# Causal mask of a flash-style attention: a TensorE product on the scores replaced by a VectorE minimum on the probabilities

## The edit

The mask products go, and with them the bf16 table. After the exponential, VectorE takes the minimum of the probabilities' 128x128 corner of both heads of a buffer with a table that holds 3e38 where a key counts and 0 where it comes later, in place. This stands at the head of VectorE's `weigh`, for the step whose product with V TensorE does at the same event, and that product waits in a diagonal step for the two minima (`clipped`) in place of the two exponentials.

```diff
--- before.py
+++ after.py
@@ -1292,6 +1292,7 @@
 C_WIDTHS = [QW] * QBLOCKS + [LAST]
 C_STEPS = sum(map(len, SPANS))
 C_BEFORE = [sum(map(len, SPANS[:q])) for q in range(BLOCKS + 1)]
+C_DIAGONALS = sum(d for spans in SPANS for _, d in spans)
 C_BANKED = ("xt", "qkv", "turn", "sums", "ot", "proj")
 
 
@@ -1354,7 +1355,7 @@
     return events, fill
 
 
-def causal_attention(nc, src, x2, base, w_qkv, w_out, norm_col, cos, sin, later_in, later_t_in, ident_in):
+def causal_attention(nc, src, x2, base, w_qkv, w_out, norm_col, cos, sin, later_in, kept_in, ident_in):
 
 
 
@@ -1372,8 +1373,7 @@
         sem = lambda name: sem_(f"{tag}_{name}")
         ident = sb("ident", [P, P])
         ident_b = sb("ident_b", [P, P], BF16)
-        later, later_t, diagonal = (sb(n, [P, P]) for n in ("later", "later_t", "diagonal"))
-        later_b = sb("later_b", [P, P], BF16)
+        later, kept, diagonal = (sb(n, [P, P]) for n in ("later", "kept", "diagonal"))
         wqkv, wo, ncol = sb("wqkv", [C, 2 * C]), sb("wo", [C, C]), sb("ncol", [C, 1])
         tcos, tsin = sb("tcos", [P, TILES, CD]), sb("tsin", [P, TILES, CD])
         half = sb("half", [P, UP])
@@ -1416,6 +1416,7 @@
              "rstd2_ready", "xn_ready", "norm2_ready", "k_part_ready", "k_most_ready", "product_ready", "root_ready", "bound_part_ready",
              "bound_most_ready", "flag_ready", "slots_ready", "gen_slots_ready", "gen_ready", "gen_out", "gen_step", "row_scores",
              "row_read", "row_step"))
+        clipped = sem("clipped")
         stored = [sem(f"stored{u}") for u in range(2)]
         tile_view = lambda t, b: t[b].rearrange("(t p) c -> p t c", p=P)
         fills = ([(half[:, :], -0.5), (acc_sb[:, :], 0.0), (qkt[0][:, 0, 0:QW], 0.0)] + [(t[:, :, :, CD:CD + 1], 1.0) for t in v]
@@ -1423,7 +1424,7 @@
                  + [(t[:, :, CH:CN, 6 * CD:6 * CD + 3], 1.0) for t in slots])
         FILLS = len(fills)
         tables = ((ident[:, :], ident_in), (wqkv[:, :], w_qkv), (wo[:, :], w_out), (ncol[:, :], norm_col),
-                  (later[:, :], later_in), (later_t[:, :], later_t_in), (tcos[:, :, :], cos.rearrange("(t p) d -> p t d", p=P)),
+                  (later[:, :], later_in), (kept[:, :], kept_in), (tcos[:, :, :], cos.rearrange("(t p) d -> p t d", p=P)),
                   (tsin[:, :, :], sin.rearrange("(t p) d -> p t d", p=P)))
         CONSTS = 16 * len(tables)
         ROW_CHUNKS = [(t, h, k0, min(k0 + QW, t * P + keys_of(t))) for t in range(TILES) for h in range(CH)
@@ -1444,6 +1445,10 @@
 
         def step_of(p, q, t):
             return C_STEPS * p + C_BEFORE[q] + t
+
+        def clips_to(p, q, t):
+
+            return 2 * (p * C_DIAGONALS + sum(d for spans in SPANS[:q] for _, d in spans) + sum(d for _, d in SPANS[q][:t + 1]))
 
         def place(k):
 
@@ -1525,7 +1530,6 @@
                 dve.wait_ge(consts, START + CONSTS)
                 dve.wait_ge(filled, START + FILLS)
                 vec.tensor_copy(ident_b[:, :], ident[:, :]).then_inc(ident_b_ready, 1)
-                vec.tensor_copy(later_b[:, :], later_t[:, :]).then_inc(ident_b_ready, 1)
 
                 def centre(b, j):
                     tiles = up_tiles(j)
@@ -1731,6 +1735,16 @@
                 def weigh(p, q, t):
 
                     nb = p * BLOCKS + q - 1
+                    k = step_of(p, q, t) - 1 if p < B else C_STEPS * B - 1
+                    if k >= 0:
+                        p_, q_, t_ = place(k)
+                        first, diagonal_ = SPANS[q_][t_]
+                        if diagonal_:
+                            keys, corner = keys_of(t_), min(P, C_WIDTHS[q_] - first)
+                            for half_ in range(2):
+                                at = pb[(2 * k + half_) % PROBS][0:keys, :, first:first + corner]
+                                dve.wait_ge(exp_done, START + 2 * k + half_ + 1)
+                                vec.tensor_tensor(at, at, kept[0:keys, 0:corner].unsqueeze(1).to_broadcast([keys, 2, corner]), ALU.min).then_inc(clipped, 1)
                     if t == 0 and nb >= 0:
                         width = C_WIDTHS[nb % BLOCKS]
                         dve.wait_ge(weighed, START + step_of(p, q, t))
@@ -1760,7 +1774,7 @@
                 mm = nc.tensor
                 pe.wait_ge(consts, START + CONSTS)
                 pe.wait_ge(filled, START + FILLS)
-                pe.wait_ge(ident_b_ready, START + 2)
+                pe.wait_ge(ident_b_ready, START + 1)
                 mm.matmul(acc[:, :], qkt[0][:, 0, 0:P], qkt[0][:, 0, 0:QW], start=True, stop=True).then_inc(zeroed_acc, 1)
 
                 def xt(b, j):
@@ -1852,10 +1866,6 @@
                         for h in (2 * half_, 2 * half_ + 1):
                             ins = mm.matmul(ring[0:keys, n % RING, h % 2, first:width], qkt[p % 2][:, CH + h // 2, t * P:t * P + keys],
                                             qkt[p % 2][:, h, QW * q + first:QW * q + width], start=True, stop=True)
-                            if diagonal_:
-                                corner = min(P, width - first)
-                                ins = mm.matmul(ring[0:keys, n % RING, h % 2, first:first + corner], ident_b[:, 0:keys], later_b[:, 0:corner],
-                                                start=False, stop=True, skip_group_check=True)
                         ins.then_inc(scores_ready, 1)
 
                 def weigh(p, q, t):
@@ -1868,7 +1878,10 @@
                     keys, width = keys_of(t), C_WIDTHS[q]
                     if t == 0:
                         pe.wait_ge(acc_copied, START + p * BLOCKS + q)
-                    pe.wait_ge(exp_done, START + 2 * k + 2)
+                    if diagonal_:
+                        pe.wait_ge(clipped, START + clips_to(p, q, t))
+                    else:
+                        pe.wait_ge(exp_done, START + 2 * k + 2)
                     pe.sem_inc(taken, 1)
                     for h in range(CH):
                         probs = pb[(2 * k + h // 2) % PROBS]
@@ -2233,7 +2246,7 @@
     seq0, seq1, x2, base = (dram(n, (B, SEQP, C)) for n in ("seq0", "seq1", "x2", "base"))
     tower(nc, a, tokens, padded, seq0, seq1)
     causal_attention(nc, seq1, x2, base, a["f_qkv"], a["f_out"], a["f_norm1"], a["cos"], a["sin"], a["later"],
-                     a["later_t"], a["ident"])
+                     a["kept"], a["ident"])
     experts(nc, x2, base, out, a["e_w1"], a["e_w2"], a["e_w3"], a["selector"], a["router"],
             a["f_norm2"], a["rank"], a["ident"])
 
@@ -2306,7 +2319,7 @@
     out["cos"] = np.cos(np.concatenate([angles, angles], 1)).astype(f)
     out["sin"] = np.concatenate([-np.sin(angles), np.sin(angles)], 1).astype(f)
     out["later"] = np.triu(np.full((P, P), -1e30, f), 1)
-    out["later_t"] = out["later"].T
+    out["kept"] = np.triu(np.full((P, P), 3e38, f))
     out["cls"] = a["cls_tok"].reshape(1, C)
     out["zeros"] = np.zeros((SEQP - SEQ, C), f)
     return {k: np.ascontiguousarray(v) for k, v in out.items()}
```

## The computation

```python
h = _rmsnorm(x, ln1_w)
q = (h @ wq.T).reshape(Bx, Tx, NH, HD).transpose(0, 2, 1, 3)      # NH = 4, HD = 16
k = (h @ wk.T).reshape(Bx, Tx, NKV, HD).transpose(0, 2, 1, 3)     # NKV = 2
v = (h @ wv.T).reshape(Bx, Tx, NKV, HD).transpose(0, 2, 1, 3)
q = q * cos + _rotate_half(q) * sin
k = k * cos + _rotate_half(k) * sin
k, v = jnp.repeat(k, NREP, axis=1), jnp.repeat(v, NREP, axis=1)
scores = jnp.einsum('bhtd,bhsd->bhts', q, k) / jnp.sqrt(jnp.float32(HD))
causal = jnp.tril(jnp.ones((Tx, Tx), dtype=bool))
scores = jnp.where(causal[None, None], scores, jnp.float32(-1e+30))
att = jax.nn.softmax(scores, axis=-1)
y = jnp.einsum('bhts,bhsd->bhtd', att, v).transpose(0, 2, 1, 3).reshape(Bx, Tx, Cx)
```

## Baseline

| what | value |
|---|---|
| median of 3 runs | 15184.48 us (15180.42 to 15188.07) |
| the profiled execution's own time | 15180.49 us |
| its span | 15178.4 us |
| TensorE busy | 13022.5 us (86%) |
| ScalarE busy | 11346.1 us (75%) |
| VectorE busy | 6332.0 us (42%) |
| causal attention in the span | about 11,617 to 13,442 us |
| in 12,000 to 12,500 us | TensorE 448.86, ScalarE 343.04, VectorE 246.55 us busy; granted clock 0.90 |

### Its profile

How to read it: one execution, slowest core, us unless ns; L and a number is a source line. 1 busy time by engine, 2 the same in 40 slices (tenths; PEclk the granted TensorE clock), 3 DMA queues, 4 the chain that set the end, 5 groups by cost and what they waited for, 6 DMA issues and landing times. The chain is left out here.

```text
span 15178.4 us, 277018 instructions
## 1 busy us (share of the span) xinstructions
PE 13022.5 (86%) x106548; PEld 4487.7 (30%) x106722; DVE 6332.0 (42%) x15439; ACT 11346.1 (75%) x14144; POOL 980.1 (6%) x1070
## 2 busy tenths in 40 slices
PE   5689989989998998999899899988776989887778
PEld 3432222323222332323233232321112333332222
DVE  5554443434344343334343333421004455436666
ACT  0078888898888889898988989899994666642222
POOL 1110000000000000000000000000001000000000
PEclk7699999999999999999999999999997898888888
DMA  0000000000000000000000000000000000010000
GB/s 17 14 8 9 10 9 9 5 12 9 8 5 13 7 7 12 8 8 6 13 8 7 12 8 8 7 8 5 1 1 11 16 12 16 12 23 13 13 13 6
DMA packets 519226, 148.13 MB, mean 10 GB/s; under 512 B 513939, under 2 KB 517566, under 8 KB 517974
## 3 DMA queue, kind: packets, MB, share of 16 engines
q1 hardware_dynamic: 492646, 124.36, 3.8%
q10 hardware_dynamic: 25328, 6.43, 0.2%
HBM read 71.92 MB, written 59.04 MB: 9 GB/s over the span
## 5 line engine op out<-in xcount | busy, mean ns | idle before, releaser
L1278 ACT ACTIVATE probs<-ring 128x898 f32<-128x898 f32 (+1 forms) x11200 | 9326.8, 942 | 1038.6 <-PE ring L1229 1013.8
L1213 PE MATMUL acc<-probs,v 128*5 128x449 f32 x44800 | 5353.1, 546 | 753.3 <-ACT probs L1278 678.0
L1229 PE MATMUL ring<-qt,kt 32*128 32x449 bf16 (+1 forms) x22400 | 2259.9, 362 | 155.7 <-ACT probs L1278 147.4
L1229 PEld LDWEIGHTS ring<-qt,kt 32*128 32x128 bf16 (+1 forms) x22400 | 635.9, 91 | 4549.0 <-ACT probs L1278 3733.6
L1908 ACT ACTIVATE ca_probs<-ca_ring 128x1024 f32<-128x1024 f32 (+4 forms) x1744 | 1267.2, 781 | 586.5 <-PE ca_ring L1853 402.1
L1213 PEld LDWEIGHTS acc<-probs,v 128*5 128x5 f32 x44800 | 709.7, 85 | 2175.4 <-issue 2109.5
L2218 ACT ACTIVATE moe_gate<-moe_ps_a 128x512 f32<-128x512 f32 (+1 forms) x616 | 339.9, 552 | 922.3 <-PE moe_ps_w L2179 922.3
L1875 PE MATMUL ca_acc<-ca_probs,ca_v 128*17 128x512 f32 (+4 forms) x6976 | 739.0, 499 | 29.5 <-issue 27.9
L1853 PE MATMUL ca_ring<-ca_qkt 128*128 128x512 bf16 (+4 forms) x3315 | 725.2, 332 | 35.6 <-ACT ca_probs L1908 18.5
L613 POOL TENSOR_TENSOR arena<-arena,hm 128x392 f32<-128x392 f32 x512 | 438.6, 887 | 4354.1 <-DVE arena L708 4311.8
L2178 PE MATMUL moe_ps_a<-moe_f,moe_w_whole 64*128 64x512 f32 (+1 forms) x1232 | 661.6, 618 | 29.5 <-DVE moe_hid L2109 23.5
(11 more groups left out here) (355 smaller groups left out, 12380.9 us busy)
## 6 DMA issues: line engine op xcount, KB each, us to landing
ca_x<-seq SPq DMA_DIRECT2D x16, 800.0 KB, 5.5
w_x<-tokens SPq DMA_DIRECT2D x512, 12.2 KB
tokens<-arena SPq DMA_DIRECT2D x512, 12.2 KB
w_x<-padded SPq DMA_DIRECT2D x512, 12.2 KB
padded<-arena SPq DMA_DIRECT2D x512, 12.2 KB
x<-seq SPq DMA_DIRECT2D x8, 800.0 KB, 5.4
moe_x<-x SPq DMA_DIRECT2D x8, 800.0 KB, 5.4
moe_acc<-base SPq DMA_DIRECT2D x8, 800.0 KB, 5.4
```

The source lines that it names most:

```text
L1213: ins = mm.matmul(acc[32 * h:32 * h + D + 1, 0:WIDTHS[qb]], v[b % 2][0:keys_of(t), t, 4 * hg + h, :], probs[0:keys_of(t), h % 2, 0:WIDTHS[ ...
L1229: ins = mm.matmul(ring[0:keys_of(t), n % RING, h % 2, 0:WIDTHS[qb]], kt[s % 2][rows, t * P:t * P + keys_of(t)], qt[s % 2][rows, qb * WIDE: ...
L1278: sc.activation(pb[n % PROBS][0:keys_of(t), :, 0:width], ring[0:keys_of(t), n % RING, :, 0:width], ACT.Exp).then_inc(exp_done, 1)
```

## Measured

Run time went up by 1.6%.

| | median | against before |
|---|---|---|
| before | 15182.45 us (15180.33 to 15188.07) | |
| after | 15423.38 us (15412.6 to 15436.07) | 1.0158 (95% interval 1.0141 to 1.0176) |

What follows compares the result with a forecast made beforehand. In the causal attention ScalarE's exponentials and TensorE were taken to share the limit. 175 steps at about 1.3 us, +228 us, less about 45 us for masks, gave +185 us: 15,370 us, range 15,220 to 15,520 us.

Steps and rivals of the forecast that it cites:

- mask products: Causal attention, TensorE: 800 removed, four in each of 200 diagonal steps, 0.06 us each; 48 us at most, about 45 in the sum.
- The direction and the mechanism: Diagonal steps: slower, as the product with V waits for minima behind VectorE's side work; slower by over 0.2% had chance 0.80.
- The cost of a diagonal step with side work beside it: Causal attention, 175 diagonal steps outside the last image: about 1.3 us more each.
- Beside the turning: Diagonal steps whose side work is a turn: product with V starts about 12,242.4 instead of 12,240.81 us, 1.6 us later.
- Beside the embedding: Diagonal steps with embedding as side work: product with V 3.1 us later at first, perhaps 1 to 1.5 us at following ones.
- The sum: Whole kernel: +228 us for 175 steps, less about 45 us for the masks, giving +185 us, 15,370 us.
- the minima with all waits for them: Causal attention: 175 diagonal steps at about 1.3 us, +228 us.
- The last image: Its 25 diagonal steps, with almost no side work, should gain their 0.2 us each.
- VectorE's extra work as such: Two minima per diagonal step, about 0.75 us a pair, 150 us in all on a half idle engine; place matters more.

## Afterwards

### Why the time rose, and what the prediction had right and wrong

The main cause: in a diagonal step the product with V now waits for two minima that VectorE reaches only after its share of the side work, and the next scores and exponentials stand behind that product. It is shown from two sides. With the same minima run beside the path, so that the product did not wait for them, the kernel took 15,205 us, 1.0008 of before, against 15,423 us, 1.0158: the wait is 228 us (about 198 to 258). With the minima moved ahead of the side work in VectorE's order, work and wait unchanged, it took 15,229 us: 197 us back. Minima of one partition and one query, left in the same place, still cost 198 us over a kernel without any mask (15,358 against 15,160 us).

The balance, one part taken after the other: mask products gone, -26 us (from the kernel without any mask); the minima's work in VectorE's queue, +38 us (the minima beside the path, over the kernel without any mask); the product's wait for them, +228 us (the rest); together +240 us.

Point by point:

- The direction and the mechanism, a product that waits for minima behind VectorE's side work, were forecast and hold. 15,370 us was forecast with 15,220 to 15,520 us; it became 15,423 us. It came from the order of the work in single steps of the timeline; that VectorE is busy for only 42% of the span says nothing of when it can answer.
- The cost of a diagonal step with side work beside it was put at 1.3 us. In the six middle images the loss was 35.5 us each, and 37.8 us with the 2.3 us that the mask products give back, over 25 steps: 1.5 us. Beside the turning 1.6 us was forecast, and the block of queries whose four diagonal steps meet it lost 6.5 us, 1.6 us a step. Beside the embedding 3.1 us was forecast for a first step and 1 to 1.5 us for the following ones. The block that meets the middle of the embedding lost 11.2 us, 2.8 us a step, the one that meets its start 4.6 us, the one that meets its end 0.6 us. The two blocks beside the finish of the preceding image, for which no price of its own was given, lost 7.1 and 5.5 us. That the mean of 1.3 us came near is in part luck: the single prices missed in both directions.
- The sum had no term for TensorE's clock. In the stage the granted clock fell from 0.91 to 0.85, TensorE's two levels being 1.2 and 2.4 GHz, and TensorE was busy for 73 us more though 800 products had left. In the 14 us of the fourth image's first diagonal block (12,393 to 12,407 us) it was 0.74; in the same block before the change (12,309 to 12,324 us) it was 0.90. With 2,016 further products put into these waits the stage's clock was 0.91 and the kernel took 15,376 us, 47 us less, for more work. The Trainium skill, page "TensorE: Matmul & The Clock Gate", section "What's actually happening", says that the default state is throttled and activity releases it; the filled waits agree, 0.85 against 0.91. The forecast fell short by 53 us (15,423 less 15,370). In its own terms, the minima with all waits for them were put at 228 us and cost 266 us (the 38 and the 228 us of the balance), 38 us more, and the mask products were put at 45 us and gave 26 us, 19 us less. The clock is large enough to explain the 38 us; that it is what explains them is not shown.
- The mask products were put at 45 to 48 us and gave 26 us. The price of one, 0.06 us, was right where TensorE's queue is the limit: without any mask, the 25 diagonal steps of the last image took 6.6 us less, 0.26 us a step, while the product's record is 0.226 us long and four of them would make 0.9 us. Where side work runs, only 2.3 us an image came back. The Trainium skill, page "Perfetto Trace Analysis", section "Identifying the Most-Contended Engine", says that busy time of matmuls is not a good measure of how close a kernel is to its roofline, because they are pipelined. The pipelining is in the trace: starts 0.06 us apart for records of 0.22 us.
- The last image was to gain 0.2 us in each diagonal step, since its VectorE is nearly idle. That was wrong: it lost 5.2 us, while it gained 6.6 us with no mask and 5.5 us with the minima beside the path. So even with nearly no side work the wait costs 10.7 us in 25 steps, 0.43 us each. With the minima ahead of the side work the last image gained 1.8 us, so 7.0 of the 10.7 us went away with the place alone; the little side work there is the finish of the seventh image.
- VectorE's extra work as such was forecast to matter less than its place, and had no term of its own in the sum; with the minima beside the path it is 38 us (about 18 to 58). In that kernel the copy of the accumulator at a block's end stands behind the last minima, and TensorE waited 42.6 us for it in place of 6.7 us. In the changed kernel this wait is 5.2 us: there the product with V has already waited for the same minima. So the 38 us are what the minima cost when nothing waits for their results, and the 228 us are what the wait adds; in the changed kernel itself the two cannot be told apart so sharply.

Still open: how the 42 us above before (68 us above the kernel without any mask) that remain with the minima moved ahead divide between the handoff to VectorE, the waits of the minima for the exponentials in VectorE's own queue, and the clock.

### What to carry to other kernels

Work moved from the busy engine to a half idle one is priced by where it stands in that engine's queue, and by who begins to wait for it: read one step of the timeline, and add what the other engine does there before it can answer. If the consumer must wait, put the new operation ahead of the queue's unrelated work, as soon as its input is there; here that one move was worth 197 of 241 us. The kernel still took 1.0028 of before, so the move to VectorE did not pay even then. And price what leaves TensorE by the distance between starts, in a stage that really waits for TensorE.

### What the runs showed of the hardware

Adding work made the changed kernel faster. With 16 products of 128x128 before each of 126 waits, the stage's granted clock rose from 0.85 to 0.91, the products with V of 384 columns went from 588 to 504 ns on average and those of 256 columns from 506 to 437 ns, and the kernel fell from 15,423 to 15,376 us. With them the four runs took 15,368 to 15,390 us, without them 15,413 to 15,436 us. A wait here cost more than its length, because products behind it ran at the lower level: in the fourth image's first block TensorE stood idle for 1.24, 1.53 and 1.79 us in front of three products with V, and the eight products of 256 columns behind the last of these waits took 1.06 us, at a granted clock of 0.50 from 12,404.7 to 12,407.6 us; the same eight took 0.63 us before the change, and 0.63 us with the waits filled.
